# A reordered prologue in an eight-core transformer block: loads, weight transposes, value units and norms

**Profile.** The page is one execution under the profiler, slowest core; times in us unless marked ns, Lnnn a source line. Parts: engine busy times, 40 slices in busy tenths (PEclk is TensorE's granted clock), DMA queues, the critical chain, the costliest instruction groups (busy, mean ns, idle before and its releaser), DMA issues.

```text
span 781.5 us, 11363 instructions; the slowest of 8 cores (770.7 to 781.5 us)
## 1 busy us (share of the span) xinstructions
PE 742.5 (95%) x4330; PEld 381.5 (49%) x4373; DVE 540.8 (69%) x1051; ACT 418.5 (54%) x799; POOL 105.3 (13%) x122
## 2 busy tenths in 40 slices
PE   3899889999999999999999999999999999999998
PEld 3466533334344434344343444453454444479986
DVE  4767698888788888888887888658168586710022
ACT  1354325566667676766776677656546665233210
POOL 3488200002200000000000000014035000000000
PEclk9877887888999999999999999999999999999999
DMA  7755518000019000063000120010000003538601
GB/s 207 233 164 166 159 29 138 2 0 3 2 27 139 29 1 2 2 106 61 1 3 2 33 78 1 1 28 14 1 15 0 1 0 109 179 144 255 230 14 40
DMA packets 32745, 51.16 MB, mean 65 GB/s; under 512 B 2752, under 2 KB 27835, under 8 KB 31979
## 3 DMA queue, kind: packets, MB, share of 16 engines
q1 hardware_dynamic: 30100, 38.49, 15.5%
q10 hardware_dynamic: 2304, 10.91, 8.2%
q0 software_dynamic: 288, 1.05, 0.5%
HBM read 41.65 MB, written 7.54 MB: 63 GB/s over the span
## 4 chain that ended last, share of the span: by engine, by line
PE 83%; DVE 8%; ACT 3%; DMA 2%; issue 2%; ACTq 1%; SPq 1%; POOL 0%
PE ps L834 16%; PE ps L814 13%; PE ps L724 9%; PE ps L996 7%; DVE pm L1547 7%; PE ps L944 5%; PE ps L669 4%; PE ps L1064 4%; PE ps L734 4%; PE ps L1078 4%; PE ps L716 2%; PE ps L750 2%; ACT R L1203 2%; PE ps L879 2%; DMA R<-in_L_attn_Wq_dram 2%; PE ps L953 2%
## 5 line engine op out<-in xcount | busy, mean ns | idle before, releaser
L1547 DVE TENSOR_REDUCE pm<-ps 128x1 f32<-128x512 f32 (+4 forms) x640 | 342.9, 602 | 65.6 <-PE ps L724 39.1
L1203 ACT ACTIVATE R<-ps 128x512 f32<-128x512 f32 (+1 forms) x560 | 291.6, 596 | 167.7 <-PE ps L814 102.4
L814 PE MATMUL ps<-R 99*128 99x512 bf16 (+3 forms) x640 | 211.3, 356 | 5.3 <-ACT R L1203 3.7
L724 PE MATMUL ps<-R 96*128 96x512 bf16 x384 | 147.2, 397 | 3.1 <-DVE pm L1547 2.1
L834 PE MATMUL ps<-R 128*17 128x512 f32 (+3 forms) x1280 | 135.8, 543 | 1.2 <-issue 0.2
L814 PEld LDWEIGHTS ps<-R 99*128 99x128 bf16 x640 | 61.1, 99 | 59.8 <-ACT R L1203 31.4
L724 PEld LDWEIGHTS ps<-R 96*128 96x128 bf16 x384 | 37.6, 99 | 73.7 <-DVE pm L1547 39.1
L834 PEld LDWEIGHTS ps<-R 128*17 128x17 f32 x1280 | 29.8, 97 | 71.9 <-issue 45.2
L996 PE MATMUL ps<-R 128*128 128x512 f32 x128 | 57.5, 598 | 0.0
L1381 POOL CAST negp<-negm 128x16 bf16<-128x16 f32 x16 | 3.2, 198 | 387.8 <-DVE negm L1566 378.5
L944 PE MATMUL ps<-snT,R 128*128 128x512 f32 x96 | 43.8, 601 | 0.0
(11 more groups left out here) (155 smaller groups left out, 813.6 us busy)
## 6 DMA issues: line engine op xcount, KB each, us to landing
R<-in_L_ffn_w_dram SPq DMA_DIRECT2D x16, 1024.0 KB, 6.9
R<-q_parts ACTq DMA_DIRECT2D x3, 768.0 KB
R<-k_parts ACTq DMA_DIRECT2D x3, 768.0 KB
q_parts<-R SPq DMA_DIRECT2D x4, 512.0 KB, 3.9
k_parts<-R SPq DMA_DIRECT2D x4, 512.0 KB, 2.8
R<-in_L_attn_x_dram SPq DMA_DIRECT2D x1, 2048.0 KB, 9.7
R<-q_parts ACTq DMA_DIRECT2D x3, 512.0 KB
R<-k_parts ACTq DMA_DIRECT2D x3, 512.0 KB
```

The lines of the kernel that those rows point to most:

```text
L724: last = mm(ps[:, bank, :], qt(4 * c + r), kt(4 * kc, 4), start=True, stop=True)
L814: last = mm(bank[:, i * w:(i + 1) * w], kst[g % 2][0:BROWS, h0 + i, j * P:(j + 1) * P], qst[g % 2][0:BROWS, h0 + i, (c + 1) * CH - w:(c + ...
L1203: A(Eb[s % ESLOTS][:, h0:h0 + n, 0:w], ps[:, u % NST, 0:n * w].rearrange("p (n w) -> p n w", n=n), ACT.Exp, scale=SCALE).then_inc(s_ex, 1)
L1547: mx = lambda o, i: V.tensor_reduce(o, i, AX.X, ALU.max)
```

**Old kernel.**

| | before |
|---|---|
| median of 3 runs | 778.0 us (777.85 to 783.2) |
| the profiled execution: its time / span of its slowest core | 783.42 us / 781.5 us (core 4) |
| spans of cores 0 to 7 | 771.3, 775.3, 770.7, 773.7, 781.5, 778.3, 771.6, 773.6 us |
| mean granted TensorE clock of cores 0 to 7 | 0.998, 0.995, 0.997, 0.996, 0.956, 0.959, 0.995, 0.998 |
| busy share of the span (core 4): PE, DVE, ACT, POOL | 95%, 69%, 54%, 13% |

**Computes.**

```python
h = layernorm(x) * (1 + ca) + sa                 # x: 4 x 2048 x 256
q, k, v = (h @ W.T for W in (Wq, Wk, Wv))        # 16 heads of 16
q, k = rope(q), rope(k)
x = x + ga * (softmax(causal(q @ k.T / 4)) @ v) @ Wo.T
h = layernorm(x) * (1 + cb) + sb
x = x + gb * soft_mixture(h)                     # 8 experts x 128 slots, hidden 1024
```

**Modification.**

- Both q/k weights are loaded from ACT's queue. SP waits until they have landed before it issues x chunk 1 and the rope tables; POOL issues chunks 2 and 3 after chunk 1 has landed (before: chunks 1 and 3 from POOL, 2 from SP).
- The output and value weights are loaded ahead of the tables of chunks 1 to 3, on a semaphore of their own.
- On PE the q/k weights are turned after `turn_xhat(0)`, `turn_xhat(1)` stands ahead of `project(1)`, the value weights are turned before `project(4)`, `values(0)` and `values(1)` stand ahead of `project(5)`, `values(2)` ahead of `project(6)`, and the last value units are spread between the early maxima.
- ACT's order follows. On POOL `ln1_deviation(3)` stands ahead of `rotate(0)`. On DVE the statistics and norms are moved against `products` and `remainder`.

In the part of ACT that is cut, the helper functions only move up.

```diff
@@ -361,7 +361,8 @@
         s_wqk = sem("qk_weights_loaded")
         s_wm = sem("attention_modulation_weights_loaded")
         s_wmr = sem("other_modulation_weights_loaded")
-        s_w2 = sem("value_weights_and_masks_loaded")
+        s_wv = sem("value_and_output_weights_loaded")
+        s_w2 = sem("masks_and_biases_loaded")
         s_w3 = sem("slot_embeddings_loaded")
         s_tab = [sem(f"rope_table_loaded{c}") for c in range(NC)]
         s_one = sem("ones_made")
@@ -522,13 +523,13 @@
             load_x(sp, (0,))
             wmod_rows = wmod.rearrange("(k p) n -> p k n", p=P)
             sp.dma_start(wmod_sb[:, :, 0:2 * D], wmod_rows[:, :, 0:2 * D]).then_inc(s_wm, 16)
-            load_qk_weights(sp, 0, Wq)
+            sp.wait_ge(s_wqk, 64)
+            load_x(sp, (1,))
             load_tables(sp, 0)
-            load_x(sp, (2,))
+            for w, src in ((2, Wv), (3, Wo)):
+                sp.dma_start(pw[:, w, :, :], src.rearrange("(r p) d -> p r d", p=P)).then_inc(s_wv, 16)
             for c in range(1, NC):
                 load_tables(sp, c)
-            for w, src in ((2, Wv), (3, Wo)):
-                sp.dma_start(pw[:, w, :, :], src.rearrange("(r p) d -> p r d", p=P)).then_inc(s_w2, 16)
             sp.dma_start(pmask, mask_in).then_inc(s_w2, 16)
             sp.dma_start(pmaskT, maskT_in).then_inc(s_w2, 16)
             sp.dma_start(pb1[0:E * JH, :], b1.rearrange("e (j p) -> (e j) p", p=P)).then_inc(s_w2, 16)
@@ -637,13 +638,6 @@
                 last.then_inc(s_modp, 1)
             modulation_columns(4, 0, 2 * KD)
 
-            pe.wait_ge(s_wqk, 64)
-            for w in range(2):
-                for k in range(KD):
-                    for r in range(2):
-                        last = tr(ps[:, w, (2 * k + r) * P:(2 * k + r + 1) * P], pw[:, w, r, k * P:(k + 1) * P], ident[:, :])
-            last.then_inc(s_pt, 1)
-
 
             def turn_xhat(c):
                 pe.wait_ge(s_xh, c + 1)
@@ -659,6 +653,8 @@
                 c, qk = divmod(i, 2)
                 if qk == 0:
                     pe.wait_ge(s_te, 2 * c + 2)
+                if i == 0:
+                    pe.wait_ge(s_pe_, 1)
                 if c:
                     pe.wait_ge(s_rab, i - 1)
                 elif qk:
@@ -737,11 +733,13 @@
                         last.then_inc(s_cm, 1)
 
             def values(i):
-                if i >= 2:
+                if i == 0:
+                    pe.wait_ge(s_pe_, 2)
+                if i < 2:
+                    pe.wait_ge(s_te, 7 + i)
+                else:
                     pe.wait_ge(s_vf, i - 1)
-                elif i == 0:
-                    pe.wait_ge(s_pe_, 2)
-                else:
+                if i == 3:
                     pe.wait_ge(s_pe_, 3)
                     pe.wait_ge(s_mod, 2)
                 for r in range(2):
@@ -752,26 +750,35 @@
                 last.then_inc(s_v, 1)
 
 
+            def turn_weights(first):
+                for w in (first, first + 1):
+                    for k in range(KD):
+                        for r in range(2):
+                            last = tr(ps[:, w % 2, (2 * k + r) * P:(2 * k + r + 1) * P], pw[:, w, r, k * P:(k + 1) * P], ident[:, :])
+                last.then_inc(s_pt, 1)
+
+
             turn_xhat(0)
+            pe.wait_ge(s_wqk, 64)
+            turn_weights(0)
             project(0)
+            turn_xhat(1)
             project(1)
-            turn_xhat(1)
             project(2)
             turn_xhat(2)
             project(3)
             turn_xhat(3)
+            pe.wait_ge(s_wv, 32)
+            turn_weights(2)
             project(4)
-            pe.wait_ge(s_w2, 96)
-            for w in (2, 3):
-                for k in range(KD):
-                    for r in range(2):
-                        last = tr(ps[:, w - 2, (2 * k + r) * P:(2 * k + r + 1) * P], pw[:, w, r, k * P:(k + 1) * P], ident[:, :])
-            last.then_inc(s_pt, 1)
+            values(0)
+            values(1)
+            project(5)
             pe.wait_ge(s_wmr, 16)
-            pe.wait_ge(s_te, 8)
+            pe.wait_ge(s_vf, 2)
             modulation_columns(7, 2 * KD, 2 * KD)
-            project(5)
             modulation_columns(7, 2 * KD, 2 * KD, at=2 * KD)
+            pe.wait_ge(s_w2, 64)
             tr(ps[:, 7, 0:E * JH + KD], pb1[0:E * JH + KD, :], ident[0:E * JH + KD, 0:E * JH + KD]).then_inc(s_pt, 1)
             early = iter(range(FIRST_EARLY))
 
@@ -779,23 +786,21 @@
             def early_maxima(n):
                 for _ in range(n):
                     max_unit(next(early))
-            values(0)
+            values(2)
             early_maxima(2)
             project(6)
             early_maxima(2)
             project(7)
-            values(1)
-            early_maxima(2)
-            values(2)
-            early_maxima(2)
             values(3)
             early_maxima(2)
             values(4)
             early_maxima(2)
             values(5)
+            early_maxima(2)
+            values(6)
+            early_maxima(2)
+            values(7)
             early_maxima(ROWS_AT[0] + 1 - FIRST_LOW)
-            values(6)
-            values(7)
             early_maxima(FIRST_EARLY - ROWS_AT[0] - 1)
 
@@ -1094,10 +1099,45 @@
         def _(act):
             A = nc.scalar.activation
             act.dma_start(pc[0:1, :], cond).then_inc(s_w, 16)
+            load_qk_weights(act, 0, Wq)
             load_qk_weights(act, 1, Wk)
 
             act.wait_ge(s_pt, 1)
             A(expT[:, :], ps[:, 4, 0:KD], ACT.Exp, scale=-1.0).then_inc(s_silu_e, 1)
...
 
+            act.wait_ge(s_mod, 1)
+            modulated(0)
 
             act.wait_ge(s_pt, 2)
             for w in range(2):
@@ -1105,39 +1145,6 @@
                     last = nc.scalar.copy(wqkT[:, k, 2 * w:2 * w + 2, :].rearrange("p r t -> p (r t)"),
                                           ps[:, w, k * 256:(k + 1) * 256])
             last.then_inc(s_pe_, 1)
...
-            modulated(0)
             modulated(1)
             first_part(0)
             modulated(2)
@@ -1145,37 +1152,37 @@
             first_part(1)
             modulated(3)
             second_part(1)
-            first_part(2)
-
-            act.wait_ge(s_w2, 96)
-            nc.scalar.copy(maskb[:, :, :].rearrange("p r t -> p (r t)"), pmask)
-            nc.scalar.copy(maskTb[:, :, :], pmaskT.unsqueeze(1).to_broadcast([P, HG, P])).then_inc(s_id, 1)
-
-            act.wait_ge(s_w3, 32)
-            A(psg, psg, ACT.Identity, scale=float(D) ** 0.5).then_inc(s_psg, 1)
-            slot_squares(0)
-            second_part(2)
 
             act.wait_ge(s_pt, 3)
             for w, dst in ((0, wvT), (1, woT)):
                 for k in range(KD):
                     last = nc.scalar.copy(dst[:, k, :], ps[:, w, k * 256:(k + 1) * 256])
             last.then_inc(s_pe_, 1)
+            first_part(2)
+            values(0)
+            second_part(2)
+            values(1)
             first_part(3)
+
+            act.wait_ge(s_w2, 64)
+            nc.scalar.copy(maskb[:, :, :].rearrange("p r t -> p (r t)"), pmask)
+            nc.scalar.copy(maskTb[:, :, :], pmaskT.unsqueeze(1).to_broadcast([P, HG, P])).then_inc(s_id, 1)
+            second_part(3)
+
+            act.wait_ge(s_w3, 32)
+            A(psg, psg, ACT.Identity, scale=float(D) ** 0.5).then_inc(s_psg, 1)
+            slot_squares(0)
+            first_part(4)
 
             act.wait_ge(s_pt, 4)
             nc.scalar.copy(b1T[:, :], ps[:, 7, 0:E * JH + KD]).then_inc(s_pe_, 1)
-            second_part(3)
-            first_part(4)
             slot_squares(1)
             second_part(4)
-            values(0)
+            values(2)
             first_part(5)
             slot_squares(2)
             second_part(5)
-            values(1)
             first_part(6)
-            values(2)
             second_part(6)
             values(3)
             first_part(7)
@@ -1183,9 +1190,9 @@
             second_part(7)
             slot_squares(3)
             values(5)
-            load_bias(act, 0)
             values(6)
             values(7)
+            load_bias(act, 0)
 
 
             def evacuate(k):
@@ -1355,10 +1362,6 @@
             G.memset(vall[:, :, :, HD:VC], 1.0).then_inc(s_vone, 1)
             G.memset(neghalf[:, :], -0.5).then_inc(s_half, 1)
 
-            pool.wait_ge(s_w, 32)
-            load_x(pool, (1,))
-            pool.wait_ge(s_x[0], 16)
-            load_x(pool, (3,))
 
 
             def third_part(i):
@@ -1394,10 +1397,12 @@
 
             pool.wait_ge(s_half, 1)
             ln1_deviation(0)
+            pool.wait_ge(s_x[1], 16)
+            load_x(pool, (2, 3))
             ln1_deviation(1)
             ln1_deviation(2)
+            ln1_deviation(3)
             rotate(0)
-            ln1_deviation(3)
             rotate(1)
             third_part(0)
             rotate(2)
@@ -1576,14 +1581,14 @@
             ln1_norm(0)
             modulation_columns()
             ln1_statistics(1)
```

(15 more changed lines are left out.)

**Estimate beforehand.** The prediction took the prologue as limited in turn by the q weights' landing, POOL's unbroken run, and value units 6 and 7 on PE. Gains of 3 + 3 = 6 us at full clock gave 772.5 us, range 768 to 777.

**After the run.** New time over old: 1.0182, so slower.

The changed kernel took 794.48 us (median of 4 runs, 794.11 to 834.62) against 780.27 us (777.85 to 783.2): ratio 1.0182, 95% interval 1.0135 to 1.0229. The forecast was 772.5 us. In the run of 834.62 us cores 0 to 3 had mean clocks of 0.897 to 0.902, lower than in its other three runs.

The account below looks back on a forecast made before the run.

Parts of the forecast that it names:

- The q/k weights at about 10 us and the first projection 4 us sooner: Prologue: without competing transfers ahead, q/k weights land at about 10 us instead of 18.26; first projection starts some 4 us sooner.
- POOL's unbroken run begins 3 us earlier, with chunk 2 hardly before the 20.6 us of today: Prologue: chunk 3's norm no longer precedes the third products, so POOL's back-to-back 5.5 us steps begin earlier, worth 3 us.
- the term for the late chunk: Prologue: chunk 2, issued after chunk 1 lands, was expected hardly before 20.6 us; the sum has no separate loss for it.
- 3 us from the last two value units: PE before the next maxima: value units 6 and 7 leave that stretch, saving 3 of their 3.65 us.
- What follows shifts as a whole: After the prologue: work bound by PE and DVE is unchanged and moves earlier by the full 6 us at full clock.
- 3 to 4 us gained on a core with the lower clock: Low-clock core: PE does the same work, starts about 4 us sooner and waits for chunk 1; 3 to 4 us gained.
- The strongest other side: Chunks 2 and 3, loaded in sequence, land some 10 us later and move every norm, projection and rotation: about 783 us.
- The range: Whole kernel: 768 to 777 us around 772.5; faster by over 1% 0.26, within 1% 0.69, slower by over 1% 0.05.

**Why the prediction was wrong.**

The forecast was 6 us faster, 772.5 us in a range of 768 to 777; measured were 794.5 us against 780.3. The main cause of that time is TensorE's clock, which falls for both cores of a pair together: in the profiled execution of the changed kernel every core had 159 to 161 us in which the granted clock was at most 0.81 of 2.4 GHz, and in all of its runs the mean clock of every core was 0.957 or lower, while in the profiled execution of before three of four pairs had no such stretch. Below, full and low pairs are those with a mean clock over 0.98 and of 0.945 to 0.966; spans are medians of pairs. The same changed kernel, run again on a later occasion, took 779.7 us in the three runs with full clock on all cores, where the kernel before takes 777.4 us (median of nine runs of that kind on another chip). So of the 14 us, 2.3 are the change at full clock, and most of the rest the low clock and what it makes of the change. That the change itself called for the low clock is not shown: on the later occasion 22 of its 26 counted pairs had full clock, and only 37 of 90 of the kernel before beside it.

Point by point:

- *The q/k weights at about 10 us and the first projection 4 us sooner.* Nearly so: they were there at 12.0 instead of 18.3 us, and the projection started at 18.9 instead of 22.9 us, on core 0.
- *POOL's unbroken run begins 3 us earlier, with chunk 2 hardly before the 20.6 us of today.* This is the step that failed at full clock. The order does bring the 3 us at that place: with all loads put back, the third rope products (DVE's products of a projection with the rope tables), from which POOL's run follows, started at 38.8 us instead of 42.3 (means of the cores at full clock; on core 0 38.2 instead of 41.4). But the term for the late chunk was left at about nothing, and chunk 2 came at 25.4 to 27.2 us where the profile before has 20.6 to 23.1: SP waits for the weights, POOL waits for chunk 1, and only then is chunk 2 issued, at 16.9 us. DVE does its statistics ahead of the norm of chunk 1, so PE, ready at 22.6 us, waited until 29.0 us. At full clock the third products then started at 42.9 us (mean of eight cores; 43.4 on core 0). Issued beside chunk 1 instead, chunk 2 came at 18.6 to 22.9 us, the third products started at 37.9 us, and full pairs took 770.2 us, 2.2 less than before and 4.7 less than as changed (775.0). PE's wait is the smaller part of it: with the norm of chunk 1 put ahead of the statistics of chunk 2 full pairs took 773.4 us, 1.5 less than as changed, and with the wait filled with other matmuls 774.5 us.
- *3 us from the last two value units.* Mis-sized: DVE's wait for them fell from 3.87 to 0.33 us on core 0, but the first scores then waited for the load of the first maxima, and 2.83 us of it came back. From DVE's copy of chunk 0's maxima to that of chunk 1's, behind which the scores of that chunk start, it is 0.4 us less on that core and 0.8 in the mean of the cores at full clock.
- *What follows shifts as a whole.* From the copy of chunk 1's maxima on, it held. That copy came at 108.7 us (mean of the cores of the full-clock profile) instead of 106.4 (mean of the six full cores before): +2.3 us, beside +2.5 us in the spans of full pairs. With chunks 2 and 3 sooner it was 103.8 us, or -2.6, beside -2.2. Ahead of it, it did not hold. From the third products to the copy of chunk 0's maxima it took 41.0 to 41.5 us on the full cores before, and as changed 42.5 us on three cores and 44.2 to 44.8 us on the five whose clock fell to 0.50 for a while from 61 us on, which before it did only from 79 us on. With all loads put back it took 42.5 us on one full core and 44.2 to 45.8 us on the three with such a spell from 53 to 57 us on, so that of the 3 us won there 1.0 was left at the copy of chunk 1's maxima, and full pairs took 772.5 us, where before beside them they took 772.7. Why the changed order has these spells is not shown.
- *3 to 4 us gained on a core with the lower clock.* This step failed too, and weighs most in the measured time, as all cores had the lower clock. It was the reverse: low pairs took 787.9 and 789.4 us against 779.6 to 782.5 before. Before, a low clock hardly moved the copy of chunk 1's maxima (107.4 and 105.4 us on cores 4 and 5); after, it came at 114.8 to 118.9 us. On core 0 PE stood still until 29 us, began again at half clock and was then busy for 18.00 of 18.00 us at 0.81 and, with a spell at 0.50, for 12.78 of the 13.00 us from 62 to 75 at a mean of 0.65, and POOL waited 7.10 us there (1.93 us at full clock). We read this as the loss of the slack that had hidden the clock; no run shows it by itself. Even the order alone, with the old loads, costs low pairs 6 us (785.5 against 779.6).
- *The strongest other side*, chunks 2 and 3 some 10 us late and 783 us, named the right mechanism. Chunk 2 was 3 to 6.5 us late, and at full clock that ended at 779.7 us.
- *The range* took no account of the clock, though the page before shows its price: cores 4 and 5 with 0.956 and 0.959 ended at 781.5 and 778.3 us and the cores with 0.995 or more at 770.7 to 775.3. That the measured time lay so far out is for the greater part this clock, and only 2.3 us of it the late chunk and what followed at full clock.

The Trainium skill, "TensorE: Matmul & The Clock Gate", section "The HAM clock gate", describes a peak-current limiter that takes a whole die to 13/16 of 2.4 GHz (1.95 GHz) and holds it while the load lasts. The level agrees with the 0.81 here. The extent does not: cores 4 and 5 were low while 6 and 7, of the same die, had 0.995 and 0.998. Nor does the hold: on core 0 of the changed kernel the clock was back at 1.00 by 204 us, with PE busy for 35.42 of the next 36.00 us.

**What to carry to other kernels.**

A load moved to the front only pays if what it pushes back is not what the next engine in line waits for: follow each pushed transfer to its first reader, and that reader's place in its engine's order. A wait taken off the path can uncover the load that it had covered. A gain at the head of a chain has to be followed to its end: with the old loads, the 3 us won at POOL's run were 1 us some 65 us later. Before a few microseconds are compared, list the granted clock of every core: where it differs, compare cores at the same clock, and run the kernel on a second chip before its time is put down to the change.

**What the runs showed of the hardware that was not expected.**

- The stretch at 0.81 comes for both cores of a pair, begins anywhere from 23 to 72 us, and in all 24 cores of the profiled executions that have it lasted 158 to 163 us, spells at 0.50 included: 27 to 189 us on core 4 before, 41 to 200 us on core 0 of the changed kernel, 69 to 228 us on core 2 with all loads put back.
- It cost a pair 7 to 10 us in the kernel before (for example 772.5 to 781.1 us) and 11 to 15 us in every kernel with the changed order (775.0 to 787.9 us as changed, 770.2 to 785.3 us with chunks 2 and 3 issued beside chunk 1). With the new loads and the old order it was 8 us (773.3 to 781.7).
- After a pause of 6.45 us PE's next matmuls ran at 0.50 for 5.5 us: two projections took 8.91 us, and 7.03 us with the pause filled.
- The clock also fell to 0.50 without such a pause: on core 0 of the changed kernel at full clock PE was busy for 7.00 of the 7.00 us from 55 to 62, the clock fell at 61.7 us, just after 32 matmuls of one column each (57.1 to 60.7 us), and stayed at 0.50 until 65.1 us. On core 1, with the same order of work, it stayed at 1.00.
